# Two of the four scales of the probabilities move from GpSimd to ScalarE

**Trace summary.** The page is one execution under the profiler, slowest core; times in us unless marked ns, Lnnn a source line. Parts: engine busy times, 40 slices in busy tenths (PEclk is TensorE's granted clock), DMA queues, the critical chain, the costliest instruction groups (busy, mean ns, idle before and its releaser), DMA issues.

```text
span 1327.0 us, 28196 instructions
## 1 busy us (share of the span) xinstructions
PE 1248.6 (94%) x8982; PEld 1017.4 (77%) x8982; DVE 878.3 (66%) x2646; ACT 666.0 (50%) x2022; POOL 740.0 (56%) x894
## 2 busy tenths in 40 slices
PE   3899999999999999899999998999999989999996
PEld 2688787878787878788878787878788878787774
DVE  5566677777776777777767776777766656434554
ACT  3555555555544455455544554455545566454442
POOL 2655545656664666566646665666565642344555
PEclk9999999999998999999989999999999999999998
DMA  8910000000000000000000000000000070445666
GB/s 258 314 32 1 3 1 3 17 4 18 4 17 5 17 4 18 5 18 4 17 5 17 4 18 5 17 4 18 1 17 1 17 194 29 120 126 174 186 215 207
DMA packets 61839, 70.90 MB, mean 53 GB/s; under 512 B 7072, under 2 KB 56176, under 8 KB 61680
## 3 DMA queue, kind: packets, MB, share of 16 engines
q1 hardware_dynamic: 54192, 48.91, 12.7%
q0 software_dynamic: 6912, 18.95, 4.0%
q10 hardware_dynamic: 576, 1.05, 0.2%
HBM read 35.19 MB, written 33.70 MB: 52 GB/s over the span
## 4 chain that ended last, share of the span: by engine, by line
PE 37%; POOL 29%; issue 24%; DVE 6%; DMA 2%; ACT 1%; POOLq 0%; SPq 0%; DVEq 0%; ACTq 0%
POOL probs L1108 19%; PE pj L1350 9%; PE st L560 5%; PE ov L1415 4%; PE st L1396 4%; PE st L1380 4%; POOL probs L1105 3%; POOL slots_x L982 3%; PE pj L513 3%; PE ov L579 2%; PE yb L1476 2%; POOL rstd L1088 1%; PE st L550 1%; PE pj L516 1%; DVE PT L1334 1%
## 5 line engine op out<-in xcount | busy, mean ns | idle before, releaser
L1108 POOL TENSOR_SCALAR probs<-probs,inv_sum 128x333 f32<-128x333 f32 x384 | 425.7, 1125 | 0.0
L1160 ACT ACTIVATE probs<-st,neg_max 128x333 f32<-128x333 f32 x512 | 268.8, 538 | 275.0 <-DVE neg_max L1302 275.0
L1105 POOL TENSOR_TENSOR probs<-probs,inv_sum 128x333 f32<-128x333 f32 x128 | 94.8, 741 | 407.9 <-DVE inv_sum L1313 407.7
L1302 DVE TENSOR_REDUCE neg_max<-st 128x2 f32<-128x666 f32 x256 | 205.9, 846 | 134.6 <-PE st L1396 134.6
L1380 PE MATMUL st<-ident,probs 128*128 128x128 f32 (+1 forms) x1536 | 203.8, 272 | 1.1 <-POOL probs L1108 1.1
L1415 PE MATMUL ov<-PT,V 128*64 128x256 f32 (+1 forms) x1536 | 196.9, 392 | 0.0
L1380 PEld LDWEIGHTS st<-ident,probs 128*128 128x128 f32 (+1 forms) x1536 | 182.5, 143 | 17.3 <-POOL probs L1108 1.4
L1396 PE MATMUL st<-K_hl,Q_hl 64*128 64x334 f32 x1536 | 154.1, 332 | 19.0 <-issue 9.5
L1350 PE MATMUL pj<-wkv,lT 128*128 128x512 f32 (+1 forms) x576 | 158.4, 410 | 13.4 <-DVE Q_hl L1322 13.3
L1334 DVE COPY PT<-st 128x512 f32<-128x512 f32 x256 | 163.7, 681 | 0.8 <-PE st L1380 0.8
L1186 ACT ACTIVATE V<-pj 128x512 f32<-128x512 f32 (+1 forms) x96 | 57.3, 596 | 192.8 <-PE pj L1350 192.8
(11 more groups left out here) (176 smaller groups left out, 1722.0 us busy)
## 6 DMA issues: line engine op xcount, KB each, us to landing
slots_x<-zeros SPq DMA_DIRECT2D x10, 1032.0 KB, 13.0
V<-slots_x SPq DMA_DIRECT2D x80, 129.0 KB
yg<-routed_y SPq DMA_DIRECT2D x32, 256.0 KB, 3.5
out<-X SPq DMA_DIRECT2D x32, 128.0 KB
X<-in_x SPq DMA_DIRECT2D x2, 1024.0 KB, 14.7
w_gu<-in_L_ffn_expert_gate_w SPq DMA_DIRECT2D x2, 960.0 KB, 9.1
w_gu<-in_L_ffn_expert_up_w SPq DMA_DIRECT2D x2, 960.0 KB, 10.3
w_dn<-in_L_ffn_expert_down_w SPq DMA_DIRECT2D x1, 1920.0 KB, 12.7
```

The source lines that it names most:

```text
L1105: pool.tensor_tensor(probs[:, v, 0, 0:SKV], probs[:, v, 0, 0:SKV], inv_sum[:, v, 0:1].to_broadcast([P, SKV]), ALU.mult).then_inc(normed, 1)
L1108: pool.tensor_scalar(probs[:, v, i, 0:SKV], probs[:, v, i, 0:SKV], inv_sum[:, v, i:i + 1], None, ALU.mult).then_inc(normed, 1)
L1160: nc.scalar.activation(probs[:, v, i, 0:SKV], st_bank(i)[:, 0:SKV], ACT.Exp, bias=neg_max[:, v, i:i + 1], accum_out=sums[:, v, i:i + 1]).t ...
L1302: nc.vector.tensor_reduce(neg_max[:, v, 2 * i:2 * i + 2], st[i][:, :, 0:SKV], AX.X, ALU.max, negate=True).then_inc(maxed, 1)
```

**Starting point.**

| what | value |
|---|---|
| median of three runs | 1330.31 us |
| lowest run | 1327.8 us |
| profiled execution: time, span | 1328.71 us, 1327.0 us |
| busy: TensorE, its weight loads | 94%, 77% |
| busy: VectorE, ScalarE, GpSimd | 66%, 50%, 56% |
| GpSimd, three scales of a step (line 1108) | 425.7 us, 384 of 1125 ns |
| GpSimd, first scale of a step (line 1105) | 94.8 us, 128 of 741 ns |
| ScalarE, idle before the exponentials | 275.0 us |

**Computes.**

```python
l = layer_norm(_layernorm(x)); c = layer_norm(ctx)      # (16,256,256), (16,77,256)
q = l @ Wq                                              # 16 heads of 64
k, v = split(concatenate([c, l], axis=1) @ Wkv, 2)      # 333 keys
w = softmax(einsum('bhqd,bhkd->bhqk', q * scale, k * scale))   # float32
out = einsum('bhqk,bhkd->bhqd', w, v) @ Wo
x = x + tanh(g_xattn) * out
x = x + tanh(g_ffn) * ffn(layernorm(x))   # 16 experts, top 2, and a shared gated convolution
```

**Change tried.** Of the four tiles of a step GpSimd now scales tiles 0 and 1 alone. ScalarE scales tiles 2 and 3 with an activation (Copy, with the reciprocal as its scale), right behind its copy of the keys. TensorE waits for two semaphores, one for each engine, ahead of the transposes.

```diff
+    normed_too = sem("normed_too")
...
                 pool.wait_ge(inv_ready, m + 1)
                 pool.tensor_tensor(probs[:, v, 0, 0:SKV], probs[:, v, 0, 0:SKV],
                                    inv_sum[:, v, 0:1].to_broadcast([P, SKV]), ALU.mult).then_inc(normed, 1)
-                for i in range(1, 4):
+                for i in range(1, 2):
                     pool.tensor_scalar(probs[:, v, i, 0:SKV], probs[:, v, i, 0:SKV],
                                        inv_sum[:, v, i:i + 1], None, ALU.mult).then_inc(normed, 1)
...
                 copy(K_hl[:, r, 0, :], bank[:, 0:SKVE], ACT.Copy).then_inc(k_hi, 1)
+            if has(LAG_S):
+                m, v = PAIRS * bb + u - LAG_S, (u - LAG_S) % 2
+                act.wait_ge(inv_ready, m + 1)
+                for i in range(2, 4):
+                    copy(probs[:, v, i, 0:SKV], probs[:, v, i, 0:SKV], ACT.Copy,
+                         scale=inv_sum[:, v, i:i + 1]).then_inc(normed_too, 1)
             if p in V_STEPS and has(0):
...
             if has(LAG_T):
-                pe.wait_ge(normed, 4 * (PAIRS * bb + u - LAG_T + 1))
+                pe.wait_ge(normed, 2 * (PAIRS * bb + u - LAG_T + 1))
+                pe.wait_ge(normed_too, 2 * (PAIRS * bb + u - LAG_T + 1))
                 turned(0)
                 turned(1)
```

**Outcome.** New time over old: 0.9952, so close to no change.

The kernel with the change takes 1321.79 us (median of 9 runs, 1320.46 to 1323.39); the kernel before, beside it, 1328.06 us. The ratio is 0.9952 with a 95% interval of 0.9943 to 0.9961, so 5.2 to 7.6 us came off. The 1330.31 us in the table of before was the median of three runs of which one took 3483.99 us, so it is the higher of the two others. The profiled execution has a span of 1320.1 us (1327.0 before).

The account below looks back on a forecast made before the run. The prediction took TensorE, busy for 94% of the span, to bound the attention steps. Minus 1 us for GpSimd's wait plus 0 to 3 us for ScalarE's passes gave 1330 us, range 1323 to 1336.

Parts of the forecast that it names:

- the forecast's sum: Whole kernel: minus 1 us from TensorE's one wait for GpSimd, plus 0 to 3 us from ScalarE's added passes.
- GpSimd's scales to be off the path: Attention steps: in a step without a copy of values the first transpose starts 2.57 us after GpSimd's last scale.
- the most that lighter work on GpSimd could return: TensorE's transposes: they waited for GpSimd once, for 1.1 us, so at most that could come back.
- VectorE's lateness at the turned tiles: VectorE's path of keys and turned tiles: claimed to be ahead of the new work; scores wait for VectorE's two copies.
- The scales on ScalarE: ScalarE in attention steps: two added passes, 0.9 us a step, in idle time, overdrawn by 1 to 3 us over 32 steps.
- the prediction's own account: ScalarE's idle time: 2.04 us ahead of the copy of values in 96 steps, 0.86 us in the other 32.
- The path to slower: ScalarE: 1.11 us a scale overruns its idle time, 59 us in all, about 1389 us; slower by over 2% had chance 0.04.

**Why the prediction was wrong.**

The forecast was 1330 us within 1323 to 1336 and no change; measured were 1321.79 us, 0.48% faster, below the range. Of the 8.2 us between the two, about 2.2 lie in the base: the forecast stood on a median of 1330.31 us from three runs, and nine runs of the kernel before give 1328.06 us. On the old base the measured ratio would give 1323.9 us. The other 6 us are a gain that the forecast's sum, minus 1 plus 0 to 3 us, didn't hold.

**The step that failed.** The prediction took GpSimd's scales to be off the path because the transposes that use them start 2.57 us after the last scale, and put the most that lighter work on GpSimd could return at 1.1 us, TensorE's one wait for a scale. The scales were indeed hardly waited for. But GpSimd executes one list in order, and the scatters of the routing stood in it behind the scales. VectorE waited for them, 32.1 us in 15 waits, 13 of them in the middle of a step of the attention. So its copies of the turned tiles came late there, and TensorE can write scores only into the banks that these copies have emptied. In one such step the scores started 0.05 us behind the modelled end of the work ahead of them, and 0.07 us ahead of it after the change. With the two scales gone the scatter starts 3.1 us after its slot numbers in that batch and not 5.3 us, and over the whole run VectorE's idle time at this wait falls to 10.6 us. The prediction looked for the consumer of the moved instructions, and not for the consumers of what stood behind them on the same engine. It also took VectorE's lateness at the turned tiles as VectorE's own, when in one step of each batch GpSimd passed it on.

**The main cause, shown.** Most of the gain comes from VectorE's wait for the late scatter. With that wait alone moved to the end of VectorE's step, the scatter as late as before and no work moved between engines, the kernel took 1324.22 us, a ratio of 0.9969 (0.9958 to 0.998). With the scatters alone moved ahead of the four scales it took 1323.37 us (0.9961, 0.9945 to 0.9976). With the two extra passes on ScalarE and all four scales left on GpSimd it took 1326.44 us (0.9999, 0.9989 to 1.0009). Of the 128 steps of the attention, the thirteen that hold the wait take 98.0 us before and 95.2 us after in all, and 95.2 us in both of the kernels that only moved the scatters or the wait. Of the 21.5 us by which VectorE's idle time at this wait shrank, only 2.8 us came back in these steps. A part moved to another wait: VectorE's idle time ahead of its reciprocals, where it waits for ScalarE's exponentials, grew from 49.7 to 58.8 us.

That GpSimd keeps to the order of its list is also what the Trainium skill says in "PSUM — Partial Sum Buffer", section "Engine vs sequencer instructions": the queues of ScalarE, VectorE and GpSimd are strictly first in, first out. This trace agrees: in one batch of the kernel before, the slot numbers were ready at 626.27, the scales ended at 631.07, and the scatter started at 631.39, right behind them.

**What held.** The scales on ScalarE were estimated at 0.9 us a step, and take 1.03 us. They fit into its idle time: the copy of the third turned tile still starts 0.86 us behind the end of the copy of the keys, and with two such passes added on ScalarE alone the time stays as it was. By the prediction's own account 1.03 us in 0.86 us would be 0.17 us too much in a step without a copy of values. It isn't, as the instructions overlap there: the pair starts 0.10 us ahead of the end of the copy of the keys (599.32, 599.42), and the next copy 0.07 us ahead of the end of the pair (600.28, 600.35). The path to slower (1.1 us a scale on ScalarE, 1389 us) didn't come about, since a pair takes 1.03 us there and not 2.2.

**What stays open.** The thirteen steps account for 2.8 us of about 6.3. The step two behind each of them adds 0.5 us over the thirteen batches (107.4 us before; 106.9 us after, and 106.8 and 106.9 us with the scatters or the wait moved alone); why wasn't tried. Another 0.9 us lies in one step of the first batch, before any scatter: 7.87 us before and 6.94 us after, and 7.71 us with two of GpSimd's scales left out and nothing added on ScalarE; why only the whole change shortens it wasn't tried.

The largest difference between the two profiles lies where the loop of 16 steps turns around, 75.7 against 71.7 us for the four turns of two steps each, but two profiles of the kernel before differ by 2.1 us there themselves. The seven profiles (two of the kernel before, one each of the change and of the four edited kernels) have 28 turns, and these sort by TensorE's clock. Its granted mean over a turn, with stretches at 2.4 and at 1.2 GHz, was 1.00 (the upper level throughout) in ten turns, which took 17.1 to 18.1 us, 0.91 in sixteen, which took 18.2 to 18.7 us, and 0.83 in two, which took 19.9 us each. The last two are both in the first profile of the kernel before, so much of the 4.0 us seems to belong to that execution. The clock isn't the measured gain, though: over whole runs its mean was 0.989 to 0.993 in the nine runs with the change, and 0.988 to 0.993 in 33 runs of the kernel before.

In the two kernels with the extra passes on ScalarE it resumes its exponentials on time at the turns, and in the others up to 1.6 us late. At a mean clock of 1.00 the turns of the former took 17.1 to 17.5 us and those of the latter 17.4 to 18.1 us. With the passes alone added the interval of the ratio allows 1.5 us of gain at most. Whether this adds a microsecond or two once the scatter is early wasn't separated: the change's interval (0.9943 to 0.9961) overlaps that of the kernel with the scatters alone moved (0.9945 to 0.9976).

**What to carry to other kernels.**

When work is taken off an engine, list all that stands behind it in that engine's order, and ask who waits for each item; the consumer of the moved instruction is only the first. A wait that names a DMA may be at bottom a wait for the engine that issues it: compare the time at which its inputs were ready with the time of its issue. And where a small result of another engine is awaited in the middle of a loaded step, the wait can be moved behind the work that others need, which here gave about two thirds of the gain (a ratio of 0.9969 beside 0.9952) without moving work between engines.

**What the runs showed of the hardware.**

The same scale of 128x333 took 1126 ns as a GpSimd operation with a scalar per partition, 738 to 741 ns as a GpSimd multiplication of two tensors (one of them broadcast), and two of them took 1.03 us on ScalarE.

An indirect scatter of 128 rows held GpSimd for about 1 us, and took 2.4 to 3.6 us from issue to landing (median 2.6), so the pair released VectorE 3.9 us after the first began (631.39 to 635.26).

Where the loop of 16 steps turns, TensorE stands still for 2.1 to 2.7 us in every kernel, with nothing in the profile that it waits for. At some turns the clock falls behind that pause. The stretches of the kernel before around one turn (busy us by engine, then the granted clock, the share of DMA and GB/s):

```profile
396.00:404.00 8.00, 7.69 (x65) 6.45 (x64) 5.71 (x18) 4.34 (x14) 4.67 (x7) 1.00 0.01 3
404.00:412.00 8.00, 5.89 (x29) 4.05 (x30) 4.44 (x16) 2.58 (x9) 1.99 (x3) 0.61 0.02 6
```

From 403.69 to 406.11, mostly in the second stretch, TensorE stood for 2.42 us. There the mean granted clock of 0.61 lies between the two levels of 1.2 and 2.4 GHz, and the twelve matmuls of the scores took 2.04 us instead of 1.19.
